# First stage of an AdaLN, routing and FFN kernel: x is added onto y in SBUF by an accumulating DMA, with four y buffers

**Profile.** The page is one execution under the profiler, slowest core; times in us unless marked ns, Lnnn a source line. Parts: engine busy times, 40 slices in busy tenths (PEclk is TensorE's granted clock), DMA queues, the critical chain, the costliest instruction groups (busy, mean ns, idle before and its releaser), DMA issues.

```text
span 1267.4 us, 18880 instructions
## 1 busy us (share of the span) xinstructions
PE 1234.5 (97%) x6960; PEld 1076.1 (85%) x6960; DVE 886.1 (70%) x1117; ACT 506.8 (40%) x823; POOL 462.6 (36%) x202
## 2 busy tenths in 40 slices
PE   7989999999999999999989999999999999999997
PEld 6868888888887888888868879999999999888886
DVE  3686875866758477777784569999888888444442
ACT  3443333232233144544453245555455555422220
POOL 3333333233348243343444442232222223544442
PEclk9999999999999999999999999999999999999999
DMA  8576465565644111111113243315233240342331
GB/s 279 190 234 216 169 199 199 175 209 198 234 174 168 54 54 64 50 50 66 50 50 117 100 166 133 134 67 200 81 120 118 83 157 11 115 155 95 99 99 66
DMA packets 50127, 164.72 MB, mean 130 GB/s; under 512 B 5392, under 2 KB 5520, under 8 KB 50064
## 3 DMA queue, kind: packets, MB, share of 16 engines
q1 hardware_dynamic: 41856, 133.96, 30.7%
q10 hardware_dynamic: 5712, 20.97, 4.1%
q0 software_dynamic: 2496, 8.91, 2.1%
HBM read 126.08 MB, written 37.75 MB: 129 GB/s over the span
## 4 chain that ended last, share of the span: by engine, by line
PE 84%; DVE 10%; issue 3%; ACT 2%; DMA 0%; POOL 0%; SPq 0%; DVEq 0%; POOLq 0%; ACTq 0%
PE psum L432 28%; PE psum L433 27%; PE psum L434 27%; PE psum L595 1%; DVE plain L1546 1%; DVE split L1775 1%; DVE split L1574 1%; DVE plain L1558 1%; ACT split L982 1%; DVE plain L1386 0%; DVE plain L1427 0%; DVE plain L1406 0%; DVE split L1391 0%; DVE small L1425 0%; DVE split L1697 0%
## 5 line engine op out<-in xcount | busy, mean ns | idle before, releaser
L432 PE MATMUL psum<-split 128*128 128x512 f32 (+3 forms) x1936 | 660.8, 341 | 14.5 <-DVE plain L1406 4.8
L434 PE MATMUL psum<-split 128*128 128x512 f32 (+3 forms) x1936 | 649.9, 336 | 0.0
L433 PE MATMUL psum<-split 128*128 128x512 f32 (+3 forms) x1936 | 649.8, 336 | 0.0
L432 PEld LDWEIGHTS psum<-split 128*128 128x128 f32 x1936 | 368.5, 190 | 62.3 <-issue 10.6
L434 PEld LDWEIGHTS psum<-split 128*128 128x128 f32 x1936 | 368.6, 190 | 37.5
L433 PEld LDWEIGHTS psum<-split 128*128 128x128 f32 x1936 | 369.1, 191 | 33.1
L1230 POOL TENSOR_TENSOR split<-plain,split 128x1024 fp32r<-128x1024 f32 x60 | 148.3, 2481 | 109.7 <-ACT split L857 61.4
L1237 POOL TENSOR_TENSOR plain<-plain 128x1024 f32<-128x1024 f32 x32 | 109.0, 3407 | 214.5 <-ACT plain L878 206.9
L1345 POOL TENSOR_TENSOR split<-ffn_raw,split 128x1024 fp32r<-128x1024 f32 x30 | 76.0, 2533 | 233.8 <-ACT split L1131 233.8
L1813 DVE TENSOR_TENSOR m_parts<-plain,m_parts 128x512 fp32r<-128x512 f32 x32 | 68.7, 2154 | 84.6 <-ACT m_parts L1160 84.6
L1355 POOL TENSOR_TENSOR split<-down_raw,split 128x1024 fp32r<-128x1024 f32 x32 | 77.8, 2432 | 87.0 <-ACT split L1169 87.0
(11 more groups left out here) (135 smaller groups left out, 1290.1 us busy)
## 6 DMA issues: line engine op xcount, KB each, us to landing
plain<-wstream SPq DMA_DIRECT2D x60, 512.0 KB, 3.5
ffn_raw<-wstream SPq DMA_DIRECT2D x30, 1024.0 KB, 6.6
plain<-x_t SPq DMA_DIRECT2D x64, 256.0 KB, 2.7
plain<-x_rows SPq DMA_DIRECT2D x32, 512.0 KB, 5.3
out<-plain SPq DMA_DIRECT2D x32, 512.0 KB, 4.1
down_raw<-wstream SPq DMA_DIRECT2D x32, 512.0 KB, 3.4
y_middle<-plain ACTq DMA_DIRECT2D x16, 512.0 KB, 2.8
y_first<-plain ACTq DMA_DIRECT2D x8, 512.0 KB, 5.9
```

The source lines that it names most:

```text
L432: nc.tensor.matmul(out_ap, w_hl[0], x_hl[0], start=start, stop=False, skip_group_check=True)
L433: nc.tensor.matmul(out_ap, w_hl[0], x_hl[1], start=False, stop=False, skip_group_check=True)
L434: return nc.tensor.matmul(out_ap, w_hl[1], x_hl[0], start=False, stop=stop, skip_group_check=True)
```

**Starting point.**

| what | value |
| --- | --- |
| time, median of 3 runs | 1269.92 us (1268.33 to 1270.72) |
| the profiled execution: its own time, its span | 1269.73 us, 1267.4 us |
| busy: PE, PEld, DVE, ACT, POOL | 97%, 85%, 70%, 40%, 36% |
| PE in the chain that ended last | 84% |
| PE busy from 100 to 350 us | 250.00 of 250.00 us |
| PE busy from 60 to 100 us, granted clock | 35.16 of 40.00 us, 0.96 |
| PE busy from 350 to 400 us, granted clock | 48.86 of 50.00 us, 1.00 |
| POOL x + y (L1237), 128x1024 | 32 times, mean 3407 ns |
| DVE chunk scaling (L1386), 128x512 | 64 times, mean 1259 ns |
| plain<-x_rows loads, 512 KB | 32 times, 5.3 us to landing |
| out<-plain stores, 512 KB | 32 times, 4.1 us to landing |

**Reference program.**

```python
# x: (8, 512, 1024) f32, cond: (8, 512)
q = relu(cond @ W3 + b3)                          # (8, 1024)
v_sum = sum(x, axis=1, keepdims=True)
y = relu(((512 * x + v_sum) * q[:, None, :]) @ W2 + b2)   # first stage

# routed FFN on y (8, 512, 1024): the 64 best rows of each batch
scores = y @ w_router; idx = sort(top_k(scores))
sel = y[idx]
h = rms_norm(sel) ; q, k, v with rotary angles by row position ; causal attention over all selected rows
x1 = sel + attn @ wo ; processed = x1 + swiglu(rms_norm(x1))
gate = sigmoid(scores[idx])
ffn = y with rows idx replaced by gate * processed + (1 - gate) * sel
out = x + ffn
```

**Modification.** x's rows are no longer loaded into their own buffer. After y has been sent to DRAM and scored, GpSimd issues a DMA that reads x's rows and adds them onto y in SBUF; SyncE stores y itself to out. y takes the four buffers that held x; the two old y buffers are only used for early weight loads.

```diff
-        xrow = kib(8, 24).rearrange("p (s n) -> p s n", s=TT)
-        y = kib(24, 32).rearrange("p (s n) -> p s n", s=2)
+        y = kib(8, 24).rearrange("p (s n) -> p s n", s=TT)
+        y_early = kib(24, 32).rearrange("p (s n) -> p s n", s=2)
...
-            for j in range(TT):
-                if j < 3:
-                    sp.wait_ge(w_lo, 6 + j)
-                load_x(0, j)
             def store(b, j):
                 t = b * TT + j
-                sp.wait_ge(out_row, t + 1)
-                sp.dma_start(out[bass.ds(t * P, P), :], xrow[:, j, :]).then_inc(d_out[j], 16)
+                sp.wait_ge(d_x[j], 16 * b + 16)
+                sp.dma_start(out[bass.ds(t * P, P), :], y[:, j, :]).then_inc(d_out[j], 16)
...
-                    if j < 2 and (not known or b > 0):
-                        sp.wait_ge(d_out[j + 2], 16 * b)
-                        load_x(b, j + 2)
-                    if j >= 2 and (not known or b < BATCH - 1):
-                        sp.wait_ge(d_out[j - 2], 16 * b + 16)
-                        load_x(b + 1, j - 2)
...
             def x_plus_y(b, j):
                 t = b * TT + j
-                pool.wait_ge(y_relu, t + 1)
-                pool.wait_ge(d_x[j], 16 * b + 16)
-                nc.gpsimd.tensor_tensor(xrow[:, j, :], xrow[:, j, :], y[:, j % 2, :], ALU.add).then_inc(out_row, 1)
+                pool.wait_ge(y_score, t + 1)
+                pool.wait_ge(d_y[j], 16 * b + 16)
+                pool.dma_start(y[:, j, :], x_rows[bass.ds(t * P, P), :], accum_op=ALU.add).then_inc(d_x[j], 16)
...
             def gather(k):
-                for s in range(2):
-                    pool.wait_ge(d_y[s], 16 * TT * (k + 1))
+                for s in range(TT):
+                    pool.wait_ge(d_y[s], 32 * (k + 1))
...
             def y_tile(i, p, j, final=False):
-                after(dve, d_y[j % 2], 16 * half)
-                after(dve, y_score, t - 1)
-                after(dve, out_row, t - 1)
+                after(dve, d_out[j], 16 * b)
+                if isinstance(t, int) and t < TT - 1:
+                    dve.wait_ge(w_lo, KC)
-                nc.vector.tensor_tensor(y[:, j % 2, :], pair(banks), bias_row, ALU.add).then_inc(y_biased, 1)
+                nc.vector.tensor_tensor(y[:, j, :], pair(banks), bias_row, ALU.add).then_inc(y_biased, 1)
```

More of the change, by code:

```diff
@@ L133, in build @@
         raw = kib(64, 76).rearrange("p (s n) -> p s n", s=3)
-        raw_w2 = [raw[:, 0, :], raw[:, 1, :], raw[:, 2, :], y[:, 0, :], y[:, 1, :]] + [xrow[:, s, :] for s in range(3)]
+        raw_w2 = [raw[:, 0, :], raw[:, 1, :], raw[:, 2, :], y_early[:, 0, :], y_early[:, 1, :]] + [y[:, 1 + s, :] for s in range(3)]
         raw_wv = [raw[:, 0, :], raw[:, 1, :], raw[:, 2, :], kib(0, 4), kib(4, 8)]
@@ L189, in build @@
         d_x = [sem(f"d_x{s}") for s in range(TT)]
-        d_y = [sem(f"d_y{s}") for s in range(2)]
+        d_y = [sem(f"d_y{s}") for s in range(TT)]
         d_out = [sem(f"d_out{s}") for s in range(TT)]
@@ L207, in build @@
         w2_used, wv_used, w_used = sem("w2_used"), sem("wv_used"), sem("w_used")
-        y_mm, y_biased, y_relu, y_score, out_row = (sem(n) for n in (
-            "y_mm", "y_biased", "y_relu", "y_score", "out_row"))
+        y_mm, y_biased, y_relu, y_score = (sem(n) for n in (
+            "y_mm", "y_biased", "y_relu", "y_score"))
         score_T, top_max, top_cut, top_mask, top_rank, rank_bc = (sem(n) for n in (
@@ L308, in load_xT @@
                 sp.dma_start(xT[:, kc % 4, :], x_t[c]).then_inc(d_xT[kc % 4], 16)
-            def load_x(b, j):
-                sp.dma_start(xrow[:, j, :], x_rows[bass.ds((b * TT + j) * P, P), :]).then_inc(d_x[j], 16)
             sp.dma_start(condT, cond_t).then_inc(d_cond, 16)
@@ L877, in y_out @@
                 act.wait_ge(y_biased, t + 1)
-                nc.scalar.activation(y[:, j % 2, :], y[:, j % 2, :], ACT.Relu).then_inc(y_relu, 1)
+                nc.scalar.activation(y[:, j, :], y[:, j, :], ACT.Relu).then_inc(y_relu, 1)
                 act.wait_ge(y_relu, t + 1)
-                act.dma_start(dst[bass.ds(row, P), :], y[:, j % 2, :]).then_inc(d_y[j % 2], 16)
+                act.dma_start(dst[bass.ds(row, P), :], y[:, j, :]).then_inc(d_y[j], 16)
             def routed(k):
@@ L1395, in y_tile @@
                 b = i * 2 + p
-                t, half = b * TT + j, 2 * b + j // 2
+                t = b * TT + j
                 if final:
@@ L1410, in y_tile @@
                     after(dve, score_T, i)
-                nc.vector.scalar_tensor_tensor(junk[:, 0:D], y[:, j % 2, :], 1.0, wr_row, ALU.mult, ALU.mult,
+                nc.vector.scalar_tensor_tensor(junk[:, 0:D], y[:, j, :], 1.0, wr_row, ALU.mult, ALU.mult,
                                                accum_out=sc[:, j, p:p + 1]).then_inc(y_score, 1)
```

**Estimate beforehand.** TensorE was taken to bound the stage, busy throughout from 100 to 350 us. A gain of about 5 us at the start less 2.5 us for late angles at the end gave 1267.4 us, range 1261.5 to 1275 us.

**After the run.** Run time stayed within half a per cent, up by 0.44%.

The changed kernel takes 1277.76 us in the median of 20 runs, against 1269.61 us for 20 runs of the kernel before: slower by 0.6% in the medians. Its times form two groups with nothing between them: 16 runs lie between 1276.86 and 1278.81 us, 4 between 1264.68 and 1265.44 us. The ratio over all of them is 1.0044, 95% interval 1.0029 to 1.0059. The profiled execution, 1277.43 us with a span of 1275.7 us, belongs to the upper group.

A forecast was written before the change was run, and what follows sets the result against it.

The forecast's parts named there:

- TensorE bounds the stage: From 100 to 350 us TensorE is busy all the time, so work taken from GpSimd there is worth nothing.
- The gain at the start: Tiles 0 to 5: without GpSimd's addition 6.3 us a tile, not 8.0; TensorE's 4.84 us bias-step wait shrinks; about 5 us gained.
- The loss at the end by late angles: Angle gathers queue behind the new accumulating DMA's 512 KB, so angles reach TensorE late for two tiles; 2.5 us lost.
- the room of 2.1 us: Before the change, the angle gather issued at 365.3 us lands 2.1 us before TensorE needs it at 371.1.
- The other waits have room: A y buffer is wanted again after some 43 us; store, accumulation and store take about 20, so no loss.
- The strongest way to slower: An accumulation takes about 15 us, angle gathers stall TensorE twice for some 13 us: 1278 us; chance of slower 0.20.

**Why the prediction was wrong.**

It forecast 1267.4 us, a gain of 5 us at the start less 2.5 us at the end, and a range of 1261.5 to 1275 us; measured were 1277.76 us, above the range, with 4 of 20 runs at 1264.68 to 1265.44 us.

The main cause: one subtraction of VectorE (a low part of a gathered tile, both inputs in SBUF) takes 13.36 us in place of 3.42 (1.22 us where GpSimd leaves it alone). GpSimd issues its last accumulating DMA and goes straight on to five subtractions of weights, and VectorE gets in only when that run breaks. The last top-k stands behind this instruction, TensorE waits 10.6 us for it with nothing else to do, in place of 0.7, and the clock falls. With the same run of subtractions held back until VectorE is done, the kernel takes 1265.13 us, 4.8 us faster than the kernel before on the same chip (1269.96 us). Without the last tile's DMA the time is 1264.18 us; with a plain DMA in its place it is 1278.31 us.

Point by point:

- That TensorE bounds the stage and that GpSimd's work there is worth nothing from 100 to 350 us was right: TensorE is busy for all of that time in both traces.
- The gain at the start, forecast at about 5 us from a pace of 6.3 us a tile, was right in mechanism and size. The pace is 6.2 us, the wait fell from 4.84 to 1.28 us, the clock from 60 to 100 us rose from 0.96 to 1.00, and at the last batch the kernel is 5.57 us ahead. With four buffers alone, GpSimd's additions kept, the wait is 4.84 us again and the time 1268.94 us. The Trainium skill's page "SBUF — State Buffer", in "Who interferes with whom", says that VectorE in a 2-port mode, which a tensor_scalar can enter, and GpSimd exclude each other from a shared pair of ports; the trace agrees, with 2.99 us for a pair of scalings beside an addition and 1.10 us without; in which mode they ran no row shows.
- The loss at the end by late angles, 2.5 us, was mis-sized: it is 0. The prediction let the gather queue for 5 to 8 us behind the new DMA (less the room of 2.1 us that makes 2.9 to 5.9 us, not the 2 to 5 it wrote); measured, the angles land 1.0 us later than before, counted from their issue. y's store there lands in 3.7 us in the median and not 4.6, the accumulating DMA in 5.6, and the angles in 4.7 us. An angle gather issued at 360.55 us is expected at 365.3 us by that, and TensorE reads it at 365.56 us without a wait. That the gather is held up a little by the DMA ahead of it fits (3.7 us before), but the room was just enough. With this term at 0 the sum would have been 1264.9 us, close to the 1265.13 us of the kernel in which VectorE is not shut out.
- The step that failed is "The other waits have room". Its reason covers only the y buffers; the wait of TensorE for the last top-k stood in the sum at nothing, without a reason, and it became 10.6 us. GpSimd's last subtractions do start at about the same time relative to the tile as before (5.89 us after its ReLU has ended, in place of 5.65), but the prediction did not ask what a DMA issue in the place of an addition does to VectorE's instructions beside the run that follows, though its own gain came from VectorE and GpSimd slowing each other.
- The strongest way to slower, in which slow accumulations make the angles late, came near the time (1278 us) by luck, with the wrong mechanism: neither slow accumulations (6.2 us in the median over the kernel, 9.7 at most) nor angles had a part in it.

What the loss is made of can be read from 400 to 430 us. TensorE's work falls from 29.32 to 19.35 us there, by the wait of 10.6 us, and the granted clock is 0.50, the lower level of 1.2 GHz, from 410 to 420 us, after TensorE had stood idle since some 404 us; it is at 1.00 again from 422 us. The profiled execution with the run held back spans 1264.1 us, the changed kernel 1275.7 us, 11.6 us more. TensorE's first matmul on the top-k's ranks starts at 405.27 us with the run held back and at 414.95 us in the changed kernel, 9.7 us later: the wait, less what the held run costs (1.4 us of waiting for its first subtraction in place of 0.6). The tenth y matmul behind it starts at 408.49 and at 420.80 us, 12.3 us later, so the slow clock costs 2.6 us. Where the other 0.7 us come back is not shown.

Left open: why VectorE is shut out of this run when GpSimd issues a DMA directly ahead of it. It was not the data (a plain DMA does it too), nor the time in which the DMA is under way (6.2 us in the median, against 12.11 us of shutting out), nor which of the two instructions starts first (VectorE delayed into the middle of the run was shut out to its end, 10.37 us; VectorE started first with no DMA nearby was not held up, 1.23 us). Nor is a DMA issue ahead of a run enough by itself: in the changed kernel's trace an earlier run of three subtractions begins 0.41 us after GpSimd has issued an angle gather, and a VectorE instruction with two SBUF inputs gets in when the first of them ends (3.43 us). Whether the pause or the kind of DMA makes the difference was not tried. Nor is it shown by a trace what the 4 lower runs of 20 did differently; their times are those of the kernel in which VectorE is not shut out.

**What to carry to other kernels.**

Taking work from GpSimd can pay on VectorE, where instructions of the two slow each other, and only in the stretch where VectorE sets the pace; look there first. But ask also what the removed instruction stood in front of: a run of GpSimd instructions that now follows directly on a DMA issue may shut out a VectorE instruction with two SBUF inputs for the whole run, as it did here for the last tile, and a wait of GpSimd for that instruction costs little (TensorE waited 1.4 us for the run's first subtraction here, against 0.6, and 10.6 us for the top-k were saved). When a kernel's times fall into two groups, take the profile of one apart by the longest single instruction against its usual time.

**What the runs showed of the hardware that was not expected.**

- One VectorE instruction of 1.22 us was held up through five GpSimd instructions of about 2.4 us (13.36, 13.33 us) or four (10.37 us) when GpSimd had issued a DMA of 512 KB directly ahead of them, and only through what was left of one (2.55, 3.42 us) when an addition, or nothing, stood ahead; behind an angle gather, 0.41 us after its issue, another VectorE instruction of 1.22 us also got in after one (3.43 us). The page "SBUF — State Buffer" of the Trainium skill says in "Who interferes with whom" that a VectorE instruction with two SBUF inputs contends with a GpSimd instruction that reads SBUF, and in "SBUF: two separate sides" that the one that starts first has the shared ports for its whole instruction. The trace agrees with the contention; that the wait reaches over several instructions of GpSimd is more than the page says.
- A DMA issued by GpSimd costs that engine little: 852 ns in the median for 128 rows of 4 KB, against 3407 ns in the mean for the addition, and the accumulation lands 6.2 us after the issue in the median, against 5.3 us for the plain loads from SyncE in the kernel before. The changed kernel's row for this line (min, median, max):

```profile
L1223 POOL DMA_DIRECT2D plain<-x_rows x32: 843/852/1127, 57.4 to 385.6; - x32
...
DMA to landing us min/median/max: 5.3/6.2/9.7
```
